# Causal attention beside an fp8 FFN on one core: fewer transfers for the row maxima, a reordered end, and the causal mask of the two-head banks added by VectorE

### What is the reference?

```python
# x: (16, 256, 256) f32; 16 heads of 16
xn = layernorm(x)
# attention, fp32, 16 sequences of 256 tokens
qkv = (xn @ w_qkv).reshape(b, s, 3, 16, 16); q, k, v = qkv[:, :, 0] / 4, qkv[:, :, 1], qkv[:, :, 2]
scores = where(causal, einsum('bqhd,bkhd->bhqk', q, k), -1e10)
attn = softmax(scores)
attn_out = einsum('bhqk,bkhd->bqhd', attn, v).reshape(b, s, 256) @ w_out
# FFN, fp8 (e4m3) operands, 1024 hidden
act = gelu(qdot(xn, w_gating[0])) * qdot(xn, w_gating[1])
out = x + attn_out + qdot(act, w_linear)
```

### What does the change do?

It has three parts. (1) The stack and q/k part buffers are laid out with the 128-token tile outside of the q/k side, and the maxima's columns in `row_max` are ordered so that one transfer places both tiles: `place_max` issues 4 transfers in place of 8. The pieces that `fill_stack` reads are now 128 tokens wide. (2) In the calls for two-head banks, `put_mask` is not run and VectorE's one reduce over both banks becomes four fused add-and-maximum operations; the four-head call keeps its masks and its reduce. (3) At the end, the output projections of the last batches are moved behind the products with v, `ot_part` has two buffers, VectorE does the sum of batch 14 in place of ScalarE's copy and GpSimd's addition, and twelve filler transposes are dropped.

```diff
-        stack = [sb(f"stack{i}", [P, PAIRS, 2, S], F32R) for i in range(NB)]
+        stack = [sb(f"stack{i}", [P, PAIRS, QT, 2, P], F32R) for i in range(NB)]
...
-        qk_part = sb("qk_part", [P, 2, 4, S], F32R)
+        qk_part = sb("qk_part", [P, 2, QT, 4, P], F32R)
...
-        ot_part = xt_part[:, :, :, 0:S]
+        ot_part = [xt_part[:, :, :, i * S:(i + 1) * S] for i in range(2)]
...
                 for slot, parts in enumerate((slice(QHI, KLO), slice(QHI, KLO + 1, 2), slice(QLO, KLO, 2))):
-                    sp.dma_start(stack[b % NB][slot:P:4, half, :, :].bitcast(F32),
-                                 qk_part[:, g, parts, :].bitcast(F32)).then_inc(stacked[g], 16)
+                    sp.dma_start(stack[b % NB][slot:P:4, half, :, :, :].bitcast(F32),
+                                 qk_part[:, g, :, parts, :].bitcast(F32)).then_inc(stacked[g], 16)
...
                 for i in range(P // 32):
-                    for t in range(QT):
-                        first = t * P + 32 * i
-                        sp.dma_start(stack[b % NB][ROW:P:64, 4 * c:4 * c + 4, 0, first:first + 32].bitcast(F32),
-                                     max_rows[32 * i + PAIRS * t:32 * i + PAIRS * (t + 1), c, :]).then_inc(max_in[c], 16)
+                    sp.dma_start(stack[b % NB][ROW:P:64, 4 * c:4 * c + 4, :, 0, 32 * i:32 * (i + 1)].bitcast(F32),
+                                 max_rows[32 * i:32 * i + 2 * PAIRS, c, :]).then_inc(max_in[c], 16)
...
-                heads, width = (2, 2 * P) if ii else (4, P)
-                to = row_max[:, c, 0:2 * PAIRS].rearrange("p (t u h) -> p t u h", t=QT, u=2)
-                nc.vector.tensor_reduce(to[:, ii, :, 4 - heads:4], max_ps[:, 0:2, :].rearrange("p e (h k) -> p e h k", k=width),
-                                        axis=AXIS_X, op=ALU.max).then_inc(max_done, 1)
+                to = row_max[:, c, 0:2 * PAIRS].rearrange("p (u h t) -> p t u h", t=QT, u=2)
+
+                def masked_max(bank, i, u, h):
+                    return nc.vector.tensor_tensor_reduce(
+                        masked[bank][:, i, :], max_ps[:, bank, i * 2 * P:(i + 1) * 2 * P],
+                        causal[:, :, :].rearrange("p a k -> p (a k)"), 1.0, -3e38,
+                        ALU.add, ALU.max, to[:, 1, u, h:h + 1])
+
+                if ii == 0:
+                    last = nc.vector.tensor_reduce(to[:, 0, :, :], max_ps[:, 0:2, :].rearrange("p e (h k) -> p e h k", k=P),
+                                                   axis=AXIS_X, op=ALU.max)
+                else:
+                    for u in range(2):
+                        for i in range(2):
+                            last = masked_max(u, i, u, 2 + i)
+                last.then_inc(max_done, 1)
...
-                    for i in range(2):
-                        for u in range(2):
-                            put_mask(u, slice(64 * u, 64 * u + 64), heads, i)
+                    if ii == 0:
+                        for i in range(2):
+                            for u in range(2):
+                                put_mask(u, slice(64 * u, 64 * u + 64), i)
...
             times_v(LAST - 1, 1)
             scores(None, (LAST, 1, 0))
-            pe.wait_ge(o_by_q_done, turned(LAST - 1, 0))
-            for c in range(2):
-                project_out(LAST - 2, c)
             scores(None, (LAST, 1, 1))
             pe.wait_ge(o_by_q_done, turned(LAST - 1, 1))
             times_v(LAST, 0)
-            pe.wait_ge(y_summed, 1)
             for c in range(2):
-                project_out(LAST - 1, c)
+                project_out(LAST - 2, c)
             pe.wait_ge(exp_done, 2 * (GROUPS * B - 1))
             times_v(LAST, 1)
             for c in range(2):
+                project_out(LAST - 1, c)
+            for c in range(2):
                 project_last(c)
-                if c == 0:
-                    for i in range(12):
-                        nc.tensor.transpose(ps[:, 4, 0:P], ident[:], ident[:])
```

More of the change, by code:

```diff
@@ L91, in attention_ffn @@
         xs = [sb(f"xs{i}", [P, 2, KD, S], F32R) for i in range(2)]
-        qk_part = sb("qk_part", [P, 2, 4, S], F32R)
-        spare = qk_part[0:2 * DH, 0, 0:2, :].bitcast(F32)
+        qk_part = sb("qk_part", [P, 2, QT, 4, P], F32R)
+        spare = qk_part[0:2 * DH, 0, 0, :, :].bitcast(F32).rearrange("p (t a) s -> p t a s", a=2)
         v_aug = [sb(f"v_aug{i}", [P, QT, H, 2 * DH], F32) for i in range(3)]
@@ L98, in attention_ffn @@
         causal = sb("causal", [P, QT, P], BF16)
-        masked = sb("masked", [P, 2, 2 * P], BF16)
+        masked = [x8[:, i, :, :].rearrange("p k s -> p (k s)").bitcast(BF16).rearrange("p (h k) -> p h k", h=2) for i in range(2)] + [sb("masked", [P, 2, 2 * P], BF16)]
         r_den = sb("r_den", [P, H], F32)
@@ L181, in out_bank @@
         def out_bank(b):
-            return ps[:, 3, :] if b == LAST else misc[:, 0, :]
+            return ps[:, 3, :] if b == LAST else ps[:, 4, :] if b == LAST - 1 else misc[:, 0, :]
         def exp_banks(b, ii):
@@ L226, in load_ahead @@
                 if c >= 2:
-                    sp.dma_start(stack[c - 2][3:P:4, :, :, :].rearrange("p j a s -> p j (a s)").bitcast(F32),
-                                 spare[:, :, :].rearrange("p a s -> p (a s)").unsqueeze(1).broadcast_to([2 * DH, PAIRS, 2 * S])
+                    sp.dma_start(stack[c - 2][3:P:4, :, :, :, :].rearrange("p j t a s -> p j (t a s)").bitcast(F32),
+                                 qk_part[0:2 * DH, 0, 0, :, :].bitcast(F32).rearrange("p a s -> p (a s)").unsqueeze(1).broadcast_to([2 * DH, PAIRS, 2 * S])
                                  ).then_inc(stack_spare, 16)
@@ L256, in place_max @@
                 for i in range(P // 32):
-                    for t in range(QT):
-                        first = t * P + 32 * i
-                        sp.dma_start(stack[b % NB][ROW:P:64, 4 * c:4 * c + 4, 0, first:first + 32].bitcast(F32),
-                                     max_rows[32 * i + PAIRS * t:32 * i + PAIRS * (t + 1), c, :]).then_inc(max_in[c], 16)
+                    sp.dma_start(stack[b % NB][ROW:P:64, 4 * c:4 * c + 4, :, 0, 32 * i:32 * (i + 1)].bitcast(F32),
+                                 max_rows[32 * i:32 * i + 2 * PAIRS, c, :]).then_inc(max_in[c], 16)
             def store_y(b):
-                sp.wait_ge(*((y_summed, 1) if b == LAST - 2 else (y_summed, 2) if b == LAST else (y_done, min(b + 1, LAST - 1))))
+                sp.wait_ge(*((y_summed, b - LAST + 3) if b >= LAST - 2 else (y_done, b + 1)))
                 sp.dma_start(out_tiles[b], y[b % 2][:, :, :]).then_inc(y_stored[b % 2], 16)
@@ L362, in make_spare @@
             def make_spare():
-                link(nc.gpsimd.memset(spare[:, :, :], 0.0))
+                link(nc.gpsimd.memset(spare[:, :, :, :], 0.0))
                 for u in range(2):
-                    for row, side, first, many, value in ((0, 0, 0, 64, MASKED), (0, 1, 64, 64, 1.0), (1, 0, P, 64, MASKED),
-                                                          (1, 1, P + 64, 64, 1.0), (DH - 1, 1, 0, S, -1.0)):
-                        part = spare[:, side, first:first + many]
+                    for row, t, side, first, many, value in ((0, 0, 0, 0, 64, MASKED), (0, 0, 1, 64, 64, 1.0), (1, 1, 0, 0, 64, MASKED),
+                                                             (1, 1, 1, 64, 64, 1.0), (DH - 1, 0, 1, 0, P, -1.0), (DH - 1, 1, 1, 0, P, -1.0)):
+                        part = spare[:, t, side, first:first + many]
                         last = nc.gpsimd.affine_select(part, part, pattern=[[0, many]], compare_op=ALU.not_equal, fill=value,
                                                        base=-(DH * u + row), channel_multiplier=1)
-                        if u == 0 or row < DH - 1:
+                        if u == 0 or row < DH - 1 or t == 0:
                             link(last)
@@ L413, in split_ot @@
                 pool.wait_ge(ot_hi, 2 * b + c + 1)
-                nc.gpsimd.tensor_tensor(ot_part[:, 1, c, :], ot_raw[:, c, :], ot_part[:, 0, c, :].bitcast(F32),
+                nc.gpsimd.tensor_tensor(ot_part[b % 2][:, 1, c, :], ot_raw[:, c, :], ot_part[b % 2][:, 0, c, :].bitcast(F32),
                                         ALU.subtract).then_inc(ot_lo, 1)
             def add_x(b):
-                pool.wait_ge(y_copied, min(b + 1, LAST - 1))
+                pool.wait_ge(y_copied, b + 1)
                 nc.gpsimd.tensor_tensor(y[b % 2][:, :, :], y[b % 2][:, :, :], xres[:, b * QT:(b + 1) * QT, :], ALU.add).then_inc(y_done, 1)
@@ L443, in _ @@
             mask(LAST, 1, 1)
-            add_x(LAST - 1)
+            split_ot(LAST, 0)
         @block.vector
@@ L502, in split_qk @@
                 dve.wait_ge(qk_hi[g], b + 1)
-                nc.vector.tensor_tensor(qk_part[:, g, QLO:KLO + 1:3, :], qk_bank(b, g).rearrange("p (a s) -> p a s", a=2),
-                                        qk_part[:, g, QHI:KLO, :].bitcast(F32), ALU.subtract).then_inc(qk_lo[g], 1)
```

(63 more changed lines are left out.)

### What did one profiled run look like?

The page is one execution under the profiler, slowest core; times in us unless marked ns, Lnnn a source line. Parts: engine busy times, 40 slices in busy tenths (PEclk is TensorE's granted clock), DMA queues, the critical chain, the costliest instruction groups (busy, mean ns, idle before and its releaser), DMA issues.

```text
span 346.3 us, 9860 instructions
## 1 busy us (share of the span) xinstructions
PE 328.3 (95%) x3708; PEld 258.2 (75%) x3708; DVE 289.4 (84%) x698; ACT 211.1 (61%) x349; POOL 164.3 (47%) x244
## 2 busy tenths in 40 slices
PE   6899999999999999999999999999999999997775
PEld 6445666666678877888888888888888888886554
DVE  5887898887545798989998999899988999899574
ACT  1686777766643454757666657576666665665831
POOL 2465656433212133526645456266463663555831
PEclk9999999999999999999999999999999999999999
DMA  6996765495365153545546735646356454451011
GB/s 190 365 325 213 229 208 155 81 229 196 122 197 184 51 188 121 185 153 178 192 129 185 240 99 186 194 145 214 96 190 216 149 186 148 162 184 34 4 63 61
DMA packets 47694, 57.52 MB, mean 166 GB/s; under 512 B 5152, under 2 KB 39200, under 8 KB 47648
## 3 DMA queue, kind: packets, MB, share of 16 engines
q1 hardware_dynamic: 47648, 56.90, 52.3%
HBM read 16.78 MB, written 12.58 MB: 85 GB/s over the span
## 4 chain that ended last, share of the span: by engine, by line
PE 50%; SPq 30%; DMA 8%; DVE 6%; issue 4%; ACT 2%; DVEq 0%; ACTq 0%
SPq L259 18%; SPq L251 9%; PE ps L898 7%; PE ps L885 7%; PE ps L870 6%; PE ps L863 6%; PE ps L1016 5%; DMA arena<-in_L_ffn_w_linear_dram 4%; PE ps L905 3%; PE ps L978 3%; PE ps L1026 3%; PE ps L959 3%; PE ps L938 2%; DMA stack<-max_rows 2%; DMA xt_store<-xt_part 1%
## 5 line engine op out<-in xcount | busy, mean ns | idle before, releaser
L405 POOL TENSOR_SCALAR_AFFINE_SELECT arena<-arena 128x1024 f32<-128x1024 f32 x64 | 55.5, 867 | 82.1 <-ACT arena L725 81.3
L725 ACT ACTIVATE arena<-ps 128x1024 f32<-128x1024 f32 x64 | 65.7, 1027 | 43.6 <-PE ps L978 43.3
L570 DVE TENSOR_REDUCE row_max<-ps 128x8 f32<-128x1024 f32 x64 | 77.7, 1214 | 10.0 <-PE ps L959 10.0
L510 DVE TENSOR_TENSOR act<-ps,gate 128x512 fp8e4<-128x512 f32 x64 | 43.8, 684 | 19.8 <-ACT gate L685 18.4
L898 PE MATMUL ps<-xs,wq_part 128*128 128x256 f32 x384 | 50.9, 286 | 0.0
L685 ACT ACTIVATE gate<-ps 128x512 bf16<-128x512 f32 x64 | 38.5, 604 | 20.3 <-PE ps L863 19.7
L1016 PE MATMUL ps<-arena,v_aug 128*32 128x256 f32 (+1 forms) x1024 | 48.2, 329 | 1.3 <-DVE xn L593 1.0
L898 PEld LDWEIGHTS ps<-xs,wq_part 128*128 128x128 f32 x384 | 47.1, 188 | 2.1
L575 DVE CUSTOM_DVE_ANT_0 masked<-ps,causal 128x256 bf16<-128x256 f32 x128 | 48.5, 415 | 0.0
L1016 PEld LDWEIGHTS ps<-arena,v_aug 128*32 128x32 f32 x1024 | 28.8, 109 | 16.7 <-DVE xn L593 1.2
L863 PE MATMUL ps<-x,wg 128*128 128x512 fp8e4 x128 | 38.1, 379 | 1.0 <-ACT x L674 0.7
(11 more groups left out here) (76 smaller groups left out, 581.7 us busy)
## 6 DMA issues: line engine op xcount, KB each, us to landing
stack<-qk_part SPq DMA_DIRECT2D x96, 256.0 KB, 2.6
xt_store<-xt_part SPq DMA_DIRECT2D x16, 512.0 KB, 4.0
xs<-xt_store SPq DMA_DIRECT2D x16, 512.0 KB, 3.9
stack<-max_rows SPq DMA_DIRECT2D x256, 1.0 KB
out_dram<-w_raw SPq DMA_DIRECT2D x16, 256.0 KB, 4.1
xres<-in_L_attn_x_dram SPq DMA_DIRECT2D x7, 512.0 KB, 7.2
arena<-in_L_ffn_w_gating_dram SPq DMA_DIRECT2D x2, 1024.0 KB, 9.4
stack<-qk_part SPq DMA_DIRECT2D x4, 512.0 KB, 7.5
```

The lines of the kernel that those rows point to most:

```text
L405: nc.gpsimd.affine_select(diag, diag, pattern=[[0, 1024 // width], [1, P]], compare_op=ALU.is_ge, fill=0.0, base=0, channel_multiplier=-1) ...
L570: nc.vector.tensor_reduce(to[:, ii, :, 4 - heads:4], max_ps[:, 0:2, :].rearrange("p e (h k) -> p e h k", k=width), axis=AXIS_X, op=ALU.max ...
L725: nc.scalar.activation(arena[:, 3 * c + 2 * ii, :, :], exp_banks(b, ii)[:, 0:2, :], ACT.Exp).then_inc(exp_done, 1)
```

### How fast was the old version?

| | before |
|---|---|
| time, median of 3 (lowest to highest) | 348.62 us (348.34 to 349.8) |
| the profiled execution: its time, its span | 348.02 us, 346.3 us |
| PE, DVE, ACT, POOL busy, share of the span | 95%, 84%, 61%, 47% |
| stretch 171 to 314 us (attention): PE, DVE busy of 143 us | 141.56, 130.56 us |
| same stretch: granted clock, DMA share | 1.00, 0.52 |
| chain that ended last: PE, SyncE's queue (SPq) | 50%, 30% |
| VectorE's reduce of two banks (L570), mean of one | 1214 ns |
| VectorE's fused add-and-maximum of 256 keys (L575), mean of one, next start after | 415 ns, 0.34 us |
| end: scores of the last half start, last times_v starts, last sum starts | 331.18, 337.27, 342.96 us |

### What happened to the run time?

Faster: a run takes 1.2% less time than it did.

The changed kernel takes 344.54 us (median of 4 runs, 343.8 to 345.72) where the kernel before took 348.82 us beside it: a ratio of 0.9877, 95% interval 0.9838 to 0.9916, so 1.2% or 4.3 us faster. The profiled execution has a span of 342.1 us (before 346.3 us).

A forecast was written before the change was run, and what follows sets the result against it. The prediction took TensorE as the loop's engine with no room and SyncE's queue as slower still; 3.6 (transfers) + 4 (masks) + 1.5 (end) = 9.1 us off 348.6 gave 339.5, predicted as 340.0 us, between 335.0 and 345.5.

The forecast's parts named there:

- its direction: Whole kernel: the change makes it faster, given 0.89, against 0.05 for the same and 0.06 for slower.
- the transfers: SyncE's queue: eight fewer place_max transfers a step take 4.4 us off its 14.9, giving about 3.6 us back.
- the masks: Attention loop: two mask groups fewer a step save TensorE 7.0 us over 16 batches; VectorE waits leave 4.
- the end: Last product with v, behind a projection that waited for VectorE: moved ahead, it ends about 1.5 us sooner.
- the queue's cycle: SyncE from one fill_stack to the next: 14.9 us of issuing without a pause, losing about 1.1 us a step.
- The mask group of four matmuls: TensorE in the attention loop: one group costs 0.22 us, two a step go, 0.44 us.
- VectorE's part: Reduce becomes four operations at 0.34 us, about 0.25 more twice a step; load 13.1 against TensorE's 13.4 us.
- The rival of the prediction: Attention loop: VectorE becomes the bound and shorter fill pieces delay stacks; step 14.1 us, kernel about 352; slower given 0.06.

### Why was the prediction wrong: its direction and the transfers held, the masks did not?

**What was foreseen.** 340.0 us, from a sum of 339.5: 348.6 less 3.6 us from the transfers, 4 us from the masks and 1.5 us from the end. It came to 344.54 us where the kernel before took 348.82, a ratio of 0.988 (0.984 to 0.992): 4.3 us, just under half of the 8.6 that were forecast.

**The main cause of the gain: SyncE's queue.** Placing the maxima by four transfers for a half and not eight takes 3.9 us of issuing off each step (4.37 + 4.27 us before, 2.66 + 2.12 after). With this part of the change alone the kernel took 342.33 us beside 348.69 (ratio 0.981, 0.977 to 0.985), its span fell from 346.3 to 341.9 us, and SyncE's queue left the chain that ended last (30% before, 0% with it). That is all of the measured gain and by the medians somewhat more: the full change took 343.86 us on that chip (the intervals of the two overlap). Of the 4.4 us of span, 1.0 came in the eleven steps of the loop from 145 us on (153.51 us before, 152.53 with it) and 4.35 behind the last `project_qk` (47.80 and 43.45 us), less 0.9 us of a later start.

The forecast term was 3.6 us, TensorE's waits for placed maxima, and 4.4 us of span came. One of its readings was wrong: it took the queue's cycle for 14.9 us, from a single cycle in which one fill was stretched to 1.55 us, and the step for 13.8 us, where it is 13.87. An undisturbed cycle is 13.70 us and the mean of ten is 13.94. So the queue lost 0.07 us a step and not 1.1; it was at its edge, and the stretched cycles put it behind. The term came near because it was taken from the waits and not from this cycle.

**The step that failed: masks for VectorE, forecast 4 us of gain, in fact a loss of about 2.** The 4 us were 7.0 us saved on TensorE, less 3.0 allowed for waits on VectorE. The first number was far too large; the second came near.

- The mask group of four matmuls was priced at 0.22 us, from a piece of the chain of waits. With the masks and the reduce put back the step of the loop was 13.86 us; with the masks left out and the reduce kept it was 13.77. So a group costs 0.05 us, and all of them over 16 batches 1.6 us and not 7.0 (in times, on one chip, 341.72 and 339.86 us). The pieces of that chain are cut at modelled ends of pipelined matmuls. The timeline of the kernel before shows the start of the four masks at 224.51 us and that of the matmuls behind them at 224.60, 0.09 us later, although the masks' own duration there is 0.28 us:

```profile
224.51 0.28 PE L938 MATMUL ps<-above,pick 64*128 64x128 bf16 x4
224.60 0.48 PE L959 MATMUL ps<-stack 63*128 63x256 f32 x4
...
225.32 0.33 PE L997 MATMUL ps<-stack 64*128 64x256 f32 x1
225.33 0.33 PE L993 MATMUL ps<-stack 63*128 63x256 f32 x1
```

  The last two rows are matmuls on the two halves of the rows, and they start within 0.01 us of each other. The Trainium skill, page "TensorE: Matmul & The Clock Gate", section "Part 3: Packing small matmuls", says that matmuls placed in distinct row groups run concurrently; the trace agrees. The masks too are pairs on rows 0 to 63 and 64 to 127, which fits their small price, though no run separates that reason from others.

- VectorE's part was sized rightly as an operation (four at 0.34 us, 1.37 us, where the reduce gave way after 1.13). Its cost was then judged by how full VectorE would be over a whole step, with 3.0 us allowed for waits that no row gave; 0.23 us a step, 3.7 us over 16, came. What sets it is one handover. In the kernel before, the reduce of one half gave way at 233.92 us and TensorE's masks for the next banks started at 234.09, their weight load having waited 0.20 us for it: the two met with no slack. VectorE comes to that reduce straight from `split_qk`, which has itself waited for ScalarE's copy of what TensorE has just made. The 0.24 us more went into the step whole: the changed kernel's TensorE waits there for VectorE, 3.5 us in 14 waits, about one a step. The same exchange in the other half of the heads holds nothing up. With the four fused operations the step is 14.00 us, with the one reduce and equally no masks 13.77: 0.23 us a step.

  So the exchange saves 0.10 us and costs 0.23 us a step, 0.13 us on balance and 2.1 us over 16 steps. The times agree. On one chip the kernel took 341.72 us with the exchange undone and 344.84 with the exchange but the old end, 3.1 us apart; on another it took 342.33 us with neither the exchange nor the new end and 343.86 with both, 1.5 us apart. If the two parts simply add, the exchange costs about 2.3 us and the new end gives about 0.8. This is an estimate from medians of four executions that spread over up to 2 us.

**The end, forecast 1.5 us.** With the old end in the changed kernel the stretch from batch 15's first product with v to the end was 12.2 us in the profile, and 11.5 with the new one: 0.7 us. In ratios no difference shows (0.985 with the old end, 0.988 and 0.985 with the new). The reading of the old order as costing 1.5 us took in delay that the late queue had put there: the old order took 13.4 us in the kernel before, and 12.3 us once the transfers alone were changed. And the new order has a weak spot, a wait of 1.6 us of TensorE ahead of that product: in two of the six profiled kernels that have the new end the granted clock was down right behind it (0.79 over 329 to 337 us in one, 0.76 over 326 to 333 us in the other, where 0.51, the level of 1.2 GHz, was granted over 327.7 to 330.5 us and 1.00, that of 2.4 GHz, before it), and from that product to the end it took 13.1 us. In the three with the old end it was not.

**Not foreseen: dearer fills and a longer start.** The layout that lets one transfer place both tiles makes the fills' pieces finer. Packets rose from 47,648 to 67,872, the median landing of a fill from 2.6 to 3.3 us, and six fills take 4.25 us to issue and not 3.94. With four transfers this is hidden; with eight transfers put back in the changed kernel the queue's cycle was 14.40 us against a step of 14.00, TensorE waited 11.3 us for placed maxima, and the kernel took 355.62 us beside 350.22 (ratio 1.016). So the halved count is worth 12 us of span inside the new layout, some of it a granted clock of 0.59 over 322 to 330 us, and 4.4 together with the layout. GpSimd's two more selects moved the scaling of w_qkv 0.9 us later (36.98 to 37.92 us), and in the trace TensorE's first `project_qk` came 0.9 us later (91.61 to 92.52). How much of this counts in the end stays open: joining the selects took back about half of the 0.9 us, and the time did not move (ratio 0.985 both ways).

**The rival of the prediction** was that four operations would hold up TensorE's next banks by 0.8 us each time, that the finer fill pieces would delay the stacks, and that the step would grow to 14.1 us and the kernel to about 352. The first mechanism is the one that came, with 0.22 us and not 0.8, once a step; the second did not (with the finer pieces and the masks put back the step was 13.86 us). That the step came to 14.00, near the rival's 14.1, is in part luck: without the masks the step was 13.77 us and not the 13.4 that it started from, which made up for most of the hold-up that did not come. It did not turn the sign, because what the late queue had cost was larger.

### What carries over to other kernels?

Price a group of pipelined matmuls by how much later the next group starts, never by its duration or by its piece in a chain of waits; the packed pairs here cost 0.05 us where the chain showed 0.22. Before an engine is given more work, look for the handover at which another engine waits for it: idle share elsewhere in the step is no room there, and a handover at which one starts right as the other ends has none. Look at the weight loads too: they showed the wait before the matmuls did. Where an instruction queue issues without a pause, measure several of its cycles against the step, since one stretched cycle misleads and one undisturbed cycle does too, and count what a new layout does to the other transfers in the same queue.

### What did the runs show of the hardware?

- Issuing a `place_max` transfer took about 0.53 us of SyncE's queue whether it carried 1 KB (eight for a half, 4.27 us) or 2 KB (four, 2.12 us): its price is by the transfer here. For the 256 KB fills, pieces cut in half added 0.05 us each (3.94 to 4.25 us for six, in undisturbed cycles).
- The granted clock after the same idle time is not always the same: behind 1.61 us of idle TensorE in the same place the 32 matmuls of a product with v took 1.51 us in the profile of one kernel (granted clock 1.00 over 329 to 337 us) and 2.44 us in that of another (0.79).
- Four 256-wide fused add-and-maximum operations took 1.37 us from first start to the next start, one reduce over the same 1,024 elements of PSUM 1.13 us.
